# A decoder block on eight cores: first-half scores from on-chip floats, the second half tile by tile, row-tiled cross attention

### Which function is being tuned?

```python
x = x + self_attention(layernorm(x), W_qkv, W_o)       # x: 2 x 512 x 128 float32
x = x + cross_attention_mlp(layernorm(x), ctx, ...)    # ctx: 2 x 77 x 96
x = x + moe(layernorm(x), gate_w, w1, w2)

# self attention: 16 heads of 8 channels
scores = einsum('bhqd,bhkd->bhqk', q, k) * scale - slopes * rel    # ALiBi slopes
weights = softmax(where(causal_mask, min, scores))
out = einsum('bhqk,bhkd->bhqd', weights, v) @ W_o.T
# cross attention: 16 heads, 77 keys, biases bq, bk, bv, then an MLP
attn = softmax(einsum('bnhd,bmhd->bhnm', q, k) * scale)
h = relu(einsum('bhnm,bmhd->bnhd', attn, v) @ W1 + b1); y = h @ W2 + b2
# experts: 8, each takes its 128 most probable tokens of a sequence
probs = softmax(x @ gate_w)
top_p, top_idx = top_k(transpose(probs), 128)
out = scatter_add(top_idx, top_p * (gelu(xin @ w1) @ w2))
```

### What does the change do?

The halves now run in natural order. For the first 256 tokens, scores and maxima are float32 matmuls of 32 rows each, four at a time in four strips of TensorE's rows, from a query tile and a key tile masked by head; slopes and negated maxima come in by a second small bfloat16 matmul. The later 256 tokens go tile by tile (128 queries) with stacked operands as before, read back while the first half is at work; their maxima are copied straight into two rows of Qs. Cross attention uses float32 row strips of a masked key tile and is worked through by tiles of 128 tokens, with no trip through DRAM. Rank matmuls are row strips too. Residual, norm, MLP and gate work on blocks (0, 1), (2,), (3,). The expert weights are loaded from GpSimd's queue, and the order table is a new one, with fills in it. The diff is cut to its core.

```diff
...
-fill 6, mlp 1, sum 3, norm 3, fill 24, xnT 2 1, gate 1, weights 6, probs 1, weights 7
+ls 0, fx, ls 1, p1 0, lx 0, p1 1, wqs, xt 0 0, fill 7 7, lx 1, xc 0 0, xt 1 1, kz1 2, xc 1 1, qproj 0 3, kz 0 2,
+qproj 1 4, q0c 3, kz 1 2, kproj 0 6, qpart 0 4, kproj 1 7, kza 6, qwrite 0, qrest 0 4, mx0 0 0 1 2 3, kpart 0 0 6,
+kpart 1 0 7, qpart 1 4, kwrite 1 0, krest 0 0 6, krest 1 0 7, mr0 0 0 1 2 3, qrest 1 4, qwrite 1, kpart 0 1 6,
+vproj 0 5, hw, kpart 1 1 7, kwrite 0 0, krest 0 1 6, qpart 2 4, krest 1 1 7, kwrite 1 1, vc 0 5, ctx 4, kpart 0 2 6,
+qwrite 2, np0 0, mx0 1 0 1 2 3, fill 2 5, kpart 1 2 7, kwrite 0 1, k2c 4, kwrite 1 2, k2m, kwrite 0 2, nt0 0 5,
...
-            def negmax(n):
-                kind, b, g = GROUPS[n]
-                if kind == "cross":
-                    return
-                sp.wait_ge(s_nmT, n + 1)
-                sp.dma_start(Qs[b][MAXROW:ROWS, G * g:G * g + G], nmT[n % NMB][:]).then_inc(s_nmrow[n % NMB], 16)
...
+            def read_k(b, g):
+
+                sp.wait_ge(s_kscr[b], 16 * PARTS)
+                heads = slice(G * g, G * g + G)
+                src = k_scr[b].rearrange("p d h s -> (p d) h s")[:, heads].rearrange("a h s -> a (h s)")
+                src = src.unsqueeze(1).to_broadcast([PARTS * HD, PARTS, G * W])
+                sp.dma_start(Ks[TOP:SLOPES, b, heads].rearrange("p h s -> p (h s)"), src).then_inc(s_kstack[b][g], 16)
...
+            def first_exponents(n, p, k0, k1):
+                act.wait_ge(s_st0, n + 1)
...
+                to = prob[n % PRB][:, 2 * W0 * p:2 * W0 * p + 2 * W0].rearrange("p (c r s) -> p r c s", r=2, s=P)
+                act.activation(to, pair(k0, k1, W0).rearrange("p r (c s) -> p r c s", s=P), ACT.Exp).then_inc(s_exp0, 1)
...
+            def copy_negmax(n, k):
+                g = n - NG
+                act.wait_ge(s_nmTp, g + 1)
+                h, lt = n % NG, late_tile(n) - TH
+                act.copy(Qs[0:TOP, G * h:G * h + G, lt * P:(lt + 1) * P],
+                         ps[k].bitcast(BF16)[0:TOP, 0:S].rearrange("p (h s) -> p h s", s=P)).then_inc(s_nmT, 1)
...
+            def first_keys(j, k):
+                dve.wait_ge(s_kp, 1)
+                dve.tensor_scalar(kz[:, j], ps[k][:, 0:W], headmask[:, j:j + 1], None, ALU.mult).then_inc(s_kz, 1)
+
+            def first_maxima(n, *banks):
+                dve.wait_ge(s_mx0, n + 1)
+                if n >= 2:
+                    dve.wait_ge(s_nmp0, n - 1)
+                four = bank[:, banks[0]:banks[0] + NG, 0:W0]
+                for lt, cols in ((1, slice(0, W)), (0, slice(W, W0))):
+                    ins = dve.tensor_reduce(nmax0[n % 2][:, lt], four[:, :, cols], AX.X, ALU.max, negate=True)
+                ins.then_inc(s_mx0free, 1)
...
+            def fill(n, k):
+
+
+                bank = take(k, None, 0)
+                for _ in range(n):
+                    pe.matmul(bank[:, 0:W], idle[:, 0:P], idle[:, 0:W], start=True, stop=True)
...
+            def first_max(n, *banks):
+
+                pe.wait_ge(s_q0T, 1)
+                pe.wait_ge(s_mask, 1)
+                pe.wait_ge(s_identb, 1)
+                pe.wait_ge(s_oneb, 1)
+                pe.wait_ge(s_aux, 16 * 2 * NG)
+                if n < G // 2:
+                    pe.wait_ge(s_kz, n + 1)
+                else:
+                    pe.wait_ge(s_kza, 1)
+                places = [(i, take(k, s_mx0free, n + 1)) for i, k in enumerate(banks)]
+                for lt, col, keys_here in ((1, 0, W), (0, W, P)):
+                    for i, to in places:
+                        at = slice(VW * i, VW * i + VW)
+                        pe.matmul(to[:, col:col + keys_here], q0T[at, lt * P:(lt + 1) * P], kz[at, n, 0:keys_here],
+                                  start=(lt == 1), stop=False, tile_position=(VW * i, 0), skip_group_check=True)
+                for lt, col, keys_here in ((1, 0, W), (0, W, P)):
+                    for i, to in places:
+                        at = slice(VW * i, VW * i + PARTS)
+                        pe.matmul(to[:, col:col + keys_here], oneb[at], auxk[at, n, 0:keys_here], start=False,
+                                  stop=False, tile_position=(VW * i, 0), skip_group_check=True)
+                for i, to in places:
+                    ins = pe.matmul(to[:, P:W0].rearrange("p (n k) -> p n k", k=P), identb[:],
+                                    maskb[:].unsqueeze(1).to_broadcast([P, 2, P]), start=False, stop=True,
+                                    skip_group_check=True)
+                ins.then_inc(s_mx0, 1)
...
+            def first_scores(n, *banks):
+
+                pe.wait_ge(s_nm0T, n + 1)
+                places = [(i, take(k, s_exp0, 2 * n + i // 2 + 1)) for i, k in enumerate(banks)]
+
+                def block_places(to, j):
+                    blocks = to[:, 0:W0].rearrange("p (c s) -> p c s", s=P)
+                    return blocks[:, 0:3:2] if j == 0 else blocks[:, 1]
+
+                for j, q in ((0, slice(0, W)), (1, slice(P, W))):
+                    for i, to in places:
+                        at = slice(VW * i, VW * i + VW)
+                        pe.matmul(block_places(to, j), kz[at, n, j * P:(j + 1) * P], q0T[at, q],
+                                  start=(j == 0), stop=False, tile_position=(VW * i, 0), skip_group_check=True)
+                for j, q in ((0, slice(0, W)), (1, slice(P, W))):
+                    for i, to in places:
+                        at = slice(VW * i, VW * i + PARTS + 2)
+                        ins = pe.matmul(block_places(to, j), auxk[at, n, j * P:(j + 1) * P],
+                                        nmT0[n % 2][at, q], start=False, stop=True, tile_position=(VW * i, 0),
+                                        skip_group_check=True)
+                ins.then_inc(s_st0, 1)
...
+            def max_scores(n, i, k):
...
+                    pe.wait_ge(s_qfixed, 32)
+                    pe.wait_ge(s_kfixed, 64)
+                    pe.wait_ge(s_qstack[n % NG], 16)
+                    for half in range(HALVES):
+                        pe.wait_ge(s_kstack[half][n % NG], 16)
+                to = take(k, s_mxfree, max_count(n) + i + 1)
...
+                    pe.matmul(to[:].rearrange("p (b s) -> p b s", b=HALVES), q, k_of, start=True, stop=False,
+                              skip_group_check=True)
+                else:
+                    pe.matmul(to[:, 0:W], q, k_of[:, 0], start=True, stop=False, skip_group_check=True)
+                    pe.matmul(to[:, W:W0], q, k_of[:, 1, 0:P], start=False, stop=False, skip_group_check=True)
+                pe.matmul(to[:, t * P:(t + 1) * P], identb[:], maskb[:], start=False, stop=True, skip_group_check=True)\
+                    .then_inc(s_mx, 1)
...
+            def negmax(n, k):
+                g = n - NG
+                pe.wait_ge(s_nmp, g + 1)
+                to = take(k, s_nmT, g + 1)[:].bitcast(BF16)
+                for h in range(G):
+                    ins = pe.transpose(to[0:TOP, h * P:(h + 1) * P], nmp[g][:, :, h], identb[:])
+                ins.then_inc(s_nmTp, 1)
+
+            def scores(n, i, k):
+
+                lt, g = late_tile(n) - TH, n % NG
+                if i == 0:
+                    pe.wait_ge(s_nmT, n - NG + 1)
+                to = take(k, s_exp, exp_count(n) + i + 1)
+                for h in range(G):
+                    ins = pe.matmul(to[:, h * P:(h + 1) * P], Ks[0:USED, i // TH, G * g + h, i % TH * P:(i % TH + 1) * P],
+                                    Qs[0:USED, G * g + h, lt * P:(lt + 1) * P], start=(h == 0), stop=True,
                                     skip_group_check=True)
...
+            def cross_max(t, *to):
+
+                p, groups = cross_groups(t, to)
+                pe.wait_ge(s_q2, block_of(Q_BLOCKS, t) + 1)
+                pe.wait_ge(s_k2m, 1)
+                for i, k in groups:
+                    at = slice(VW * i, VW * i + VW)
+                    ins = pe.matmul(take(k, s_cmr, cross_step(t, p) + 1)[:, 0:G * M].rearrange("p (h k) -> p h k", k=M),
+                                    q2T[at, t * P:(t + 1) * P], k2m[at, :, 0:M], start=True, stop=True,
+                                    tile_position=(VW * i, 0))
+                ins.then_inc(s_cmx, 1)
...
+            def cross_scores(t, *to):
+
+                p, groups = cross_groups(t, to)
+                pe.wait_ge(s_cnmT, cross_step(t, p) + 1)
+                pe.wait_ge(s_picks, 16 * NG)
+                places = [(i, take(k, s_cexp, NG * t + i + 1)) for i, k in groups]
+                for j in range(G):
+                    for i, to_bank in places:
+                        at = slice(VW * i, VW * i + VW)
+                        pe.matmul(to_bank[0:M, j * P:(j + 1) * P], k2m[at, j, 0:M], q2T[at, t * P:(t + 1) * P],
+                                  start=(j == 0), stop=False, tile_position=(VW * i, 0), skip_group_check=True)
+                    for i, to_bank in places:
+                        at = slice(VW * i, VW * i + 2 * G)
```

(162 more changed lines are left out.)

1226 lines of the change are left out of this document (641 added, 585 removed).

### Where does the old version spend its time?

The page is one execution under the profiler, slowest core; times in us unless marked ns, Lnnn a source line. Parts: engine busy times, 40 slices in busy tenths (PEclk is TensorE's granted clock), DMA queues, the critical chain, the costliest instruction groups (busy, mean ns, idle before and its releaser), DMA issues.

```text
span 160.6 us, 3100 instructions; the slowest of 8 cores (153.5 to 160.6 us)
## 1 busy us (share of the span) xinstructions
PE 143.1 (89%) x1156; PEld 91.4 (57%) x1156; DVE 75.7 (47%) x235; ACT 63.2 (39%) x136; POOL 28.2 (18%) x58
## 2 busy tenths in 40 slices
PE   6569880797599999999999999999999999999993
PEld 4342760374334654676556655566545568797793
DVE  1643200499347844769524674157511421446473
ACT  3111600000443987676751455516562203291220
POOL 2540080000012213245350300000100000730000
PEclk9955997599858999999999999999965569999999
DMA  3996414213003100100014001499920000000000
GB/s 118 166 132 198 126 53 123 103 79 118 30 19 92 48 10 4 32 22 1 1 57 143 2 4 49 100 280 332 385 102 4 2 0 0 0 4 0 0 0 16
DMA packets 7090, 11.86 MB, mean 74 GB/s; under 512 B 1174, under 2 KB 4030, under 8 KB 6998
## 3 DMA queue, kind: packets, MB, share of 16 engines
q1 hardware_dynamic: 7076, 11.68, 25.1%
HBM read 10.33 MB, written 1.31 MB: 72 GB/s over the span
## 4 chain that ended last, share of the span: by engine, by line
PE 72%; DMA 17%; DVE 5%; issue 1%; POOL 1%; ACT 1%; SPq 1%; DVEq 0%; ACTq 0%
PE bank L809 10%; PE bank L949 10%; PE bank L881 8%; PE bank L918 6%; PE bank L925 5%; PE bank L1037 5%; DMA Ks<-k_scr 5%; PE bank L923 5%; PE bank L792 4%; PE bank L1044 4%; DMA Qs<-nmT 3%; DMA q_scr<-qparts 3%; DMA first_sb<-in_first 3%; DMA Qs<-q_scr 3%; PE bank L885 2%; PE bank L900 2%
## 5 line engine op out<-in xcount | busy, mean ns | idle before, releaser
L686 DVE TENSOR_REDUCE nmax<-bank 128x1 f32<-128x512 f32 (+4 forms) x60 | 33.7, 594 | 26.0 <-PE bank L885 23.0
L583 ACT ACTIVATE prob<-bank 128x512 f32<-128x512 f32 (+1 forms) x56 | 32.4, 597 | 24.8 <-PE bank L918 14.8
L809 PE MATMUL bank<-idle 128*128 128x256 bf16 x250 | 40.4, 299 | 1.2 <-DVE idle L660 1.2
L809 PEld LDWEIGHTS bank<-idle 128*128 128x128 bf16 x250 | 25.5, 107 | 10.7 <-issue 4.0
L881 PE MATMUL bank<-Ks,Qs 96*128 96x512 bf16 (+3 forms) x64 | 18.5, 334 | 5.9 <-DMA Ks<-k_scr 5.9
L519 POOL TENSOR_SCALAR_AFFINE_SELECT prob<-prob 128x256 f32<-128x256 f32 (+1 forms) x24 | 11.8, 494 | 46.6 <-ACT prob L583 46.3
L918 PE MATMUL bank<-Qs,Ks 98*128 98x256 bf16 (+1 forms) x96 | 15.6, 268 | 2.8 <-DMA Qs<-nmT 2.8
L949 PE MATMUL bank<-prob,Vs 128*32 128x256 f32 (+1 forms) x192 | 14.7, 376 | 0.0
L573 ACT COPY nmT<-bank 8x256 bf16<-8x256 bf16 x16 | 5.7, 357 | 21.5 <-PE bank L900 21.3
L703 DVE RECIPROCAL rden<-bank 128x8 f32<-128x8 f32 x16 | 3.3, 205 | 21.5 <-PE bank L792 21.4
L885 PE MATMUL bank<-maskb,identb 128*128 128x128 bf16 x64 | 13.1, 233 | 0.0
(11 more groups left out here) (126 smaller groups left out, 165.6 us busy)
## 6 DMA issues: line engine op xcount, KB each, us to landing
mw_sb<-in_mw SPq DMA_DIRECT2D x8, 512.0 KB, 9.4
Qs<-q_scr SPq DMA_DIRECT2D x16, 144.0 KB
Ks<-k_scr SPq DMA_DIRECT2D x4, 288.0 KB
q_scr<-qparts SPq DMA_DIRECT2D x4, 192.0 KB, 2.5
Ks<-in_k_fixed SPq DMA_DIRECT2D x1, 416.0 KB
Qs<-in_q_fixed SPq DMA_DIRECT2D x2, 208.0 KB
late_sb<-in_late SPq DMA_DIRECT2D x1, 390.0 KB, 10.3
k_scr<-kparts SPq DMA_DIRECT2D x3, 128.0 KB
```

Of the source, the lines that this page charges most:

```text
L583: act.activation(prob[n % PRB][0:rows, at:at + S], st_banks[seq % STB][0:rows, :], ACT.Exp)\
L686: dve.tensor_reduce(nmax[n % NMB][:, lt, heads[0]:heads[0] + len(heads)], bank, AX.X, ALU.max, negate=True).then_inc(s_mxfree, 1)
L809: pe.matmul(bank[:, 0:W], idle[:, 0:P], idle[:, 0:W], start=True, stop=True)
```

### How long did it take before?

| | before |
|---|---|
| measured time, median of 2 runs | 162.15 us (161.56 to 162.73) |
| profiled execution | 162.56 us, span 160.6 us on the slowest core |
| spans of the 8 cores | 153.5 to 160.6 us |
| TensorE matmuls busy | 143.1 us (89%), of it L809 (fills) 40.4 us |
| VectorE, ScalarE, GpSimd busy | 75.7, 63.2, 28.2 us |

### Did it help?

The edit saved 23.3% of the run time.

| | before | after |
|---|---|---|
| measured time, median | 161.84 us (160.1 to 162.73, 10 runs) | 124.09 us (123.52 to 124.94, 11 runs) |
| span of the profiled core | 160.6 us | 121.8 us |
| granted clock, mean of a core | 0.894 to 0.944 | 0.986 to 1.0 |
| TensorE, VectorE, ScalarE busy | 143.1, 75.7, 63.2 us | 114.4, 74.0, 62.2 us |

The ratio is 0.767, with a 95% interval of 0.764 to 0.770. VectorE and ScalarE are busy for nearly the same time as before; what went is time in which they waited. The profiled executions of the kernel before and of the experiment with cross attention in one strip had one die (four of the cores) at a lower clock than the other, so the sizes of their stages are rough.

What follows compares the result with a forecast made beforehand. TensorE's order of work, much of it waiting and idle matmuls, was taken as the bound. 160.6 - 22 - 13 - 10 - 3 = 113 us span, about 2 more measured, 115, rounded down to 114; range 104 to 126.

Steps and rivals of the forecast that it cites:

- The transfers: Five staging transfers of scores on TensorE's chain, at the start, before the first exponentials and before cross attention: 22 us off.
- The holes: Idle matmuls, 16 us of the chain, before transposes, maxima and copies; finer tiles with more parallel chains close most: 13 us off.
- Cross scores: Cross attention's score matmuls, 16 us of the chain; four strips side by side and a warmer clock leave about 6: 10 off.
- Ranks and reductions: Ranks for four experts at once and merged reductions: some 3 us off.
- The way to the other side: Serial float row strips cost some 30 us, a half clock another 25: near 169 us; chance of slower 0.015.

### Why was the prediction right and where it was not?

The forecast was 114 us, with a range of 104 to 126; the kernel took 124.09 us. The direction and the range held, and the gain was 38 us where 47 to 48 were forecast. The terms of the sum were off by more than their total: transfers and holes were worth less than was said, cross attention much more, for a reason that the forecast did not name. That these misses cancel to 10 us is luck.

**The main causes.** Two things make up the gain. First, the first half starts from queries and keys on the chip while the second half's stacks travel through DRAM: the first maxima start at 11.3 us instead of 29.2 us. With the first half held until those stacks were back, the first maxima started at 26.4 us and the new kernel took 142.0 us, 17.9 us more. Second, cross attention is 22.5 us shorter, 21.5 us against 44.0, and nearly half of that, 10.1 us, is a switch of row counts that the old kernel paid 64 times: it alternated a matmul over 96 rows with one over 8 rows, and each started 0.23 us after the last, for 256 columns that otherwise take 0.11 us. With the 8 rows padded by zeros to 96 in the old kernel, and nothing else changed, the step was 0.11 us, cross attention took 33.9 us, and the kernel took 149.15 us instead of 162.25 us. (Of these 13 us, 2.8 are in self attention on the slowest core and are not shown to be the padding's: seven of the eight cores took 52.6 to 53.0 us there without it, and 52.5 to 52.9 us with it.) The new kernel has both kinds of matmul in strips of 32 rows, where no such price shows. 64 times 0.12 us is 7.7 us; the clock fits the rest, as the padded kernel was granted 1.00 where the slowest core of the old one ran at half from 118 to 131 us.

The Trainium skill, page "TensorEngine Tiling (Array Packing)", section "Key Properties", says that changing the tiling mode, and not just the tile, drains TensorE. If 96 rows and 8 rows count as two modes, which is a reading of this document, the trace agrees: 0.23 us against 0.11 us.

**The transfers: 22.1 us off.** This added up five transfers found on the chain of waits. The two at the start, 10.8 us, are real and were even too small a term, as the stage lost 17.9 us. The rest is on the same chain: the projections ended at 15.1 us before and end at 11.0 us now, and 2.1 us of splitting and 0.8 us of issuing, which stood on the chain after them, no longer do. The other three, 11.3 us, were counted wrongly. The old kernel with the trip of the maxima replaced by transposes and copies, and with its cross query stacks read early (so that its cross scores are of other queries), took 162.8 us beside 162.25: no gain. The first scores started at 41.8 us on the slowest core of both, and only about 1.4 us sooner after the first maxima, because TensorE's order had other maxima and fills in front of them. What the trip of the maxima costs without its replacement, which has four times the transposes and copies of 1.00 us, no run shows. For the cross queries the answer is plainer: the early stacks added to the padded kernel gave 0.926 of the time before against 0.922, which is no gain again, and fills took their place on the chain.

**The holes: 13 us off by fewer idle matmuls.** This step failed. Idle matmuls were 16.4 us of the chain and are still 12.5 us, 3.9 us less. Self attention is not shorter but 1.8 us longer on the slowest core (57.5 against 55.7 us from its first maxima to its last values) and about 5 us longer than on the seven other cores before (52.6 to 53.0 us), although TensorE's clock is full. About 6 us of work were moved into that stage from the start and from cross attention, so by this estimate the work that was there before is not much shorter than it was. In its first part the chain goes to VectorE and back for the same four banks: after the first group's maxima it has

```profile
12.40 0.56 PE bank L1057 x4
...
13.02 1.10 issue
14.13 0.69 DVE nmax L801
14.82 0.45 issue
15.27 0.94 PE bank L1049 x16
```

that is, TensorE takes up the next maxima 2.3 us after the last. It is not idle in between: it does the splits and the matmuls for values and context, and waits 0.51 us of the 2.3. What this turn-taking costs was not tested. The idle matmuls were: without them the kernel took 119.6 us, about 4 us less by its ratio to the kernel before, and the clock was 1.00 through cross attention and the MLP. Of the 10 us between forecast and result, these fills are about 4.

**Cross scores: 10 us off, for strips side by side and a warmer clock.** The term was too small: the stage lost 22.5 us. The strips do work side by side. Four float matmuls of 128 columns take 0.94 us in one strip and four heads with their subtraction take 0.29 us in four. With all cross score and maxima matmuls in the first strip (so that the other strips' heads get its scores) the new kernel took 168.7 us. But the step overlooked that much of the old price was a switch and not columns: padding alone took 10.1 us off the stage, with no strip. Of the other 12.4 us, 3.6 us were only moved: the cross maxima of three tiles and the scores of one now run ahead of the last values of self attention. What gave the other 9 us or so was not separated. A tile of 16 heads now goes through one reduction, one transpose and one copy (the last tile in two parts), where a group of 4 heads did before, and the fills on the chain within the stage went from 7.7 us to 4.7 us.

**Ranks and reductions: 3 us.** The rank matmuls did shrink, from 2.1 to 0.9 us of the chain, but the experts' stage gained nothing: it took 20.4 to 20.5 us on four cores against 20.3 to 20.4 before, and 21.9 to 22.0 us on the other four, the slowest among them. The probabilities are worked out in eight small VectorE steps per token block for three blocks, up to 104.7 us, and TensorE waits 2 us for the last of them, on all eight cores. From 105 to 109 us the clock was then 0.57 to 0.61 on the four slower cores, where an expert's four matmuls take 1.63 us at first against 0.89 us later, and 1.00 on the others. So the 1.7 us are the clock's.

**The way to the other side** was said to be strips that run one behind another and a clock at half, ending near 169 us. Neither happened. With cross attention's matmuls alone in one strip the kernel took 168.7 us, with a clock of 0.54 to 0.60 for 60 us, so such an end is possible; that the number is so near is chance, as the forecast's 169 us was for strips that are serial everywhere.

### What carries over to other kernels?

Look at start-to-start times in the timeline, not at busy shares: TensorE read as busy 9 tenths and more in a stage in which half of each step of the scores was a switch of row counts, and the kernel with zeros in the unused rows took 0.922 of the time. Before a transfer on the chain is counted as gain, ask what stands next in the waiting engine's order; only the transfers of the start, which had little but fills beside them, gave back their length. And ask what has to be put in a transfer's place. Idle matmuls in a fixed order can lie on the path, here for about 4 us, so take them out last and measure. Compare the cores too: two of the stage differences of the slowest core came from its clock.

### What did the runs show of the hardware?

- Two bfloat16 matmuls of 256 columns over 96 and 8 rows, alternating, started every 0.23 us at full clock; over 96 and 96 rows every 0.11 us, adding into the same columns in both cases.
- A float matmul over 32 rows and a bfloat16 one over 8 rows alternate without that price: 0.94 us for four of the first and 0.23 us for four of the second, of 128 columns each, in one strip.
- The granted clock fell with TensorE read as busy all the time: to half from 118 to 131 us on the slowest core of the old kernel, and to 0.54 and 0.55 for 20 us each with the float matmuls in one strip of 32 rows.
- With zeros in 88 rows more it was 1.00 through cross attention, at the same number of matmuls.
- The load of the next weights started together with its own matmul where 96 and 8 rows alternate (102.19 us for both), and one matmul ahead, 0.11 us earlier, where both have 96 rows.
